# Decoder kernel on eight cores: expert weights without a ring, context in two transfers, last layer's weights prepared by GpSimd

## What was changed

- The ring of three slots goes: `gst` has a slot for every group, so no transfer waits for a slot. The low part of a unit is written into the first half of its own float32 slot; only the high parts have a tensor of their own (`ghi`).
- The context is loaded in two transfers, one for each half of the 256 features, with 4 KB in a row on each partition (before: four transfers, 1 KB in a row). The first layer runs over one half of the features for all experts, then the other.
- Gate and up weights of group g are issued ahead of the down weights of group g-1. The LoRA and bias inputs follow group 3 (before: 2), the up weights of the last layer come ahead of group 5 (before: after group 7), their scales and the down weights after group 7.
- TensorE's passes over an expert unit are high-high, high-low of the rows, then the low part of the weights, each with its own wait. Of the low parts GpSimd makes units 0, 2 and 3, VectorE the rest.
- The last layer's weights are turned by GpSimd: minus 7.5 and scaled, low parts, and the high part of the down weights. ScalarE keeps the high part of the up weights. VectorE and ScalarE lose the rest of this work.
- The split of the LoRA matrix `bw` moves from behind the last chunk to chunks 3 and 5.

```diff
...
+POOL_LOW = (0, 2, 3)
...
-        gst = sb("gst", [P, NS, 2, KB, BANK], F32)
-        gu = sb("gu", [P, 2, NG, 2, KB, BANK], F16)
+        gst = sb("gst", [P, NG, 2, KB, BANK], F32)
+        ghi = sb("ghi", [P, NG, 2, KB, BANK], F16)
...
+        g16 = gst[:, :, :, :, :].rearrange("p g a k n -> p (g a) (k n)").bitcast(F16)
+        def glo(u):
+            return g16[:, u, 0:KB * BANK].rearrange("p (k n) -> p k n", k=KB)
...
+        bs = ups[0:NPART * SLOT, 0:H + D]
+        vst = ups[:, H + D:H + 2 * D].rearrange("p (k c) -> p k c", k=KB)
+        early = part(0, KB * BANK).rearrange("p (k n) -> p k n", k=KB)
+        cw = dnw[:, :].bitcast(F16).rearrange("p (s k e d) -> p s k e d", s=2, k=KB, e=NE)
...
-            for e in range(NE):
-                sp.dma_start(ctxT[:, :, e, :], ctxT_d[:, :, e, :]).then_inc(ctx_loaded[e], 16)
+            for k in range(KB):
+                sp.dma_start(ctxT[:, k], ctxT_d[:, k]).then_inc(ctx_loaded[k], 16)
+            sp.dma_start(krow[:, :], k_d).then_inc(k_loaded, 16)
             sp.dma_start(rst[:, :, :], router_d).then_inc(router_loaded, 16)
-            sp.dma_start(krow[:, :], k_d).then_inc(k_loaded, 16)
-            for g in range(NG):
-                load_group(g)
+            sp.dma_start(gst[:, 0], gu_d[0]).then_inc(gu_loaded[0], 16)
+            for g in range(1, NG):
+                sp.dma_start(gst[:, g], gu_d[g]).then_inc(gu_loaded[g], 16)
+                sp.dma_start(wd[:, g - 1], down_d[g - 1]).then_inc(wd_loaded[g - 1], 16)
                 if g == 1:
                     sp.dma_start(vst[:, :, :], vT_d).then_inc(v_loaded, 16)
                 if g == 2:
                     sp.dma_start(sgst[:, :, :], sgu_d).then_inc(shared_loaded, 16)
                     sp.dma_start(swd[:, :], sdown_d).then_inc(shared_loaded, 16)
+                if g == 3:
                     sp.dma_start(ast[:, :, :], lora_a_d).then_inc(lora_loaded, 16)
                     sp.dma_start(bs[:, :], lora_b_d).then_inc(lora_loaded, 16)
                     sp.dma_start(bst[:, :, :], bup_d).then_inc(bias_loaded, 16)
                     sp.dma_start(bdn[:, :], bdn_d.broadcast_to([P, D])).then_inc(bias_loaded, 16)
-            sp.dma_start(upw[:, :].bitcast(I32), upq_d).then_inc(upq_loaded, 16)
+                if g == 4:
+                    sp.dma_start(upw[:, :].bitcast(I32), upq_d).then_inc(upq_loaded, 16)
+            sp.dma_start(wd[:, NG - 1], down_d[NG - 1]).then_inc(wd_loaded[NG - 1], 16)
+            sp.wait_ge(vals_ready, 1)
+            sp.wait_ge(bw_ready, 1)
             load_scales(ups, ups_d, KB, ups_loaded)
+            sp.wait_ge(y0_done, NE)
             sp.dma_start(dnw[:, :].bitcast(I32), dnq_d).then_inc(dnq_loaded, 16)
...
             def low_gu(u):
-                pool.wait_ge(early_ready, u + 1)
+                g, a = divmod(u, UNITS)
                 pool.wait_ge(gu_hi, u + 1)
-                gp.tensor_tensor(gu[:, 1, 0, u], early[u], gu[:, 0, 0, u], ALU.subtract).then_inc(first_lo, 1)
+                link(gp.tensor_scalar(gst[:, g, a], gst[:, g, a], WS, 1.0, ALU.mult, ALU.mult))
+                gp.tensor_tensor(glo(u), gst[:, g, a], ghi[:, g, a], ALU.subtract).then_inc(pool_lo, 1)
...
+            pool.wait_ge(h_ready, 1)
...
             pool.wait_ge(gu_loaded[0], 16)
-            scale_gu(0)
-            low_gu(0)
-            scale_gu(1)
+            link(gp.tensor_scalar(early, gst[:, 0, 0], WS, 1.0, ALU.mult, ALU.mult))
+            pool.wait_ge(gu_hi, 1)
+            gp.tensor_tensor(glo(0), early, ghi[:, 0, 0], ALU.subtract).then_inc(pool_lo, 1)
             deviation(1)
-            low_gu(1)
+            pool.wait_ge(h_ready, 2)
+            for u in POOL_LOW[1:]:
+                low_gu(u)
...
+            def halves(w):
+                return [w[:, H * k:H * (k + 1)] for k in range(KB)]
+            def centre(w):
+                for part_of_w in halves(w):
+                    last = gp.tensor_scalar(part_of_w, part_of_w.bitcast(I32), -7.5, WF, ALU.add, ALU.mult)
+                link(last)
+            def rescale(w, scales):
+                return [gp.tensor_tensor(a, a, b, ALU.mult) for a, b in zip(halves(w), halves(scales))]
+            def split_low(w, parts, done):
+                low = parts[:, 1].rearrange("p a n -> p (a n)")
+                high = parts[:, 0].rearrange("p a n -> p (a n)")
+                for a, b, c in zip(halves(low), halves(w), halves(high)):
+                    last = gp.tensor_tensor(a, b, c, ALU.subtract)
+                last.then_inc(done, 1)
+            pool.wait_ge(upq_loaded, 16)
+            centre(upw)
+            pool.wait_ge(ups_loaded, 16 * 2)
+            for scaled in rescale(upw, ups):
+                scaled.then_inc(up_ready, 1)
+            pool.wait_ge(dnq_loaded, 16)
+            centre(dnw)
             deviation(2)
+            pool.wait_ge(q_split, 2)
+            pool.wait_ge(up_hi, 1)
+            split_low(upw, upp, up_lo)
+            pool.wait_ge(dns_loaded, 16 * 2)
+            link(rescale(dnw, dns)[-1])
+            dn_high = dnp[:, 0].rearrange("p a n -> p (a n)")
+            for a, b in zip(halves(dn_high), halves(dnw)):
+                last = gp.tensor_copy(a, b)
+            link(last)
+            split_low(dnw, dnp, dn_lo)
...
+            PASSES = ((0, 0), (0, 1), (1, 0))
+            def up0(k, m, passes):
+                for w, r in passes:
+                    for e in (2 * m, 2 * m + 1):
+                        for f in range(KB):
+                            last = mm(bank(SCORE0[e])[:, P * f:P * (f + 1)], cw[:, w, k, e, P * f:P * (f + 1)], hT[:, r, k, :],
+                                      start=w + r + k + f == 0, stop=k == 1 and (w, r) == PASSES[-1] and f == KB - 1)
+                        if k == 1 and (w, r) == PASSES[-1]:
+                            last.then_inc(a0_done, 1)
...
-            up0(0)
-            up0(1)
-            up0(2)
-            down0(0)
-            up0(3)
-            for e in range(1, NE):
+            for m in range(2):
+                pe.wait_ge(ctx_hi, m + 1)
+                up0(0, m, PASSES[:1])
+            for m in range(2):
+                pe.wait_ge(ctx_lo, m + 1)
+                up0(0, m, PASSES[2:])
+            pe.wait_ge(hT_lo, 1)
+            for m in range(2):
+                up0(0, m, PASSES[1:2])
+            for m in range(2):
+                pe.wait_ge(ctx_hi, 2 + m + 1)
+                up0(1, m, PASSES[:2])
+                pe.wait_ge(ctx_lo, 2 + m + 1)
+                up0(1, m, PASSES[2:])
+            for e in range(NE):
                 down0(e)
...
+            def wait_high(u):
+                pe.wait_ge(gu_hi, u + 1)
+            def wait_low(u):
+                if u in POOL_LOW:
+                    pe.wait_ge(pool_lo, POOL_LOW.index(u) + 1)
+                else:
+                    pe.wait_ge(gu_lo, u - sum(p < u for p in POOL_LOW) + 1)
+            def gate_up_pass(c, a, w, r):
+                g, at, width = CHUNKS[c]
+                parts = glo(UNITS * g + a) if w else ghi[:, g, a]
+                for k in range(KB):
+                    last = mm(bank(2 * a + c % 2)[:, 0:width], hT[:, r, k, :], parts[:, k, at:at + width],
+                              start=w + r + k == 0, stop=w == 1 and k == KB - 1)
+                return last
+            def first_gate_up():
+                for a in range(2):
+                    wait_high(a)
+                    gate_up_pass(0, a, 0, 0)
+                pe.wait_ge(hT_lo, 2)
+                route()
+                for a in range(2):
+                    gate_up_pass(0, a, 0, 1)
+                for a, done in ((0, gate_done), (1, upp_done)):
+                    wait_low(a)
+                    gate_up_pass(0, a, 1, 0).then_inc(done, 1)
             def gate_up(c):
-                g, at, width = CHUNKS[c]
+                g = CHUNKS[c][0]
                 for a, done, freed in ((0, gate_done, silu_done), (1, upp_done, pw_done)):
-                    if g == 0:
-                        pe.wait_ge(first_lo, a + 1)
-                    else:
-                        pe.wait_ge(gu_lo, UNITS * (g - 1) + a + 1)
+                    wait_high(UNITS * g + a)
                     if c >= 2:
                         pe.wait_ge(freed, c - 1)
-                    for w, r in PASSES:
-                        if c == 0 and a == 0 and r:
-                            pe.wait_ge(hT_lo, 2)
-                            route()
-                        for k in range(KB):
-                            last = mm(bank(2 * a + c % 2)[:, 0:width], hT[:, r, k, :], gu[:, w, g, a, k, at:at + width],
-                                      start=w + r + k == 0, stop=r == 1 and k == KB - 1)
-                    last.then_inc(done, 1)
+                    gate_up_pass(c, a, 0, 0)
+                    gate_up_pass(c, a, 0, 1)
+                    wait_low(UNITS * g + a)
+                    gate_up_pass(c, a, 1, 0).then_inc(done, 1)
...
             turn_rows(1)
```

(98 more changed lines are left out.)

70 lines of the change are left out of this document (16 added, 54 removed).

## What the kernel has to compute

```python
def _L0_xattn_ref(hidden_states, token_ids, Wg, Wu, Wd):     # Wg = Wu = Wd = ctx, E = 4, D = F = 256
    expert_ids = jnp.minimum(tid // tokens_per_expert, E - 1)
    for e in range(E):
        g = silu(einsum('bsd,fd->bsf', hidden_states, Wg[e]))
        u = einsum('bsd,fd->bsf', hidden_states, Wu[e])
        y = einsum('bsf,df->bsd', g * u, Wd[e])
        out = where((expert_ids == e)[..., None], y, out)
    return out

def _L0_ffn_ref(x, router_w, Wg, Wu, Wd, Wsg, Wsu, Wsd, Wse):  # 64 experts, F = 64, top 8
    probs = softmax(xt @ router_w.T)
    top_w, top_i = top_k(probs, 8)
    comb[t, top_i] = top_w / sum(top_w)
    routed = sum_e comb[:, e, None] * (silu(xt @ Wg[e].T) * (xt @ Wu[e].T) @ Wd[e].T)
    shared = sigmoid(xt @ Wse.T) * (silu(xt @ Wsg.T) * (xt @ Wsu.T) @ Wsd.T)
    return routed + shared

def _L1_xattn_ref(qkv, y):                                     # 16 heads; k = v = y
    weight = softmax(einsum('bct,bcs->bts', q * scale, k * scale))
    return einsum('bts,bcs->bct', weight, v)

def _L1_ffn_ref(x1, w_up_q, w_up_scale, b_up, lora..., w_down_q, w_down_scale, b_down, ...):
    w_up = ((w_up_q - 7.5) * repeat(w_up_scale, 64, axis=1)).T    # 4-bit values, H = 1024
    x2 = relu(x1 @ w_up + b_up + x1 @ w_up_lora_a @ w_up_lora_b)
    w_down = ((w_down_q - 7.5) * repeat(w_down_scale, 64, axis=1)).T
    return x2 @ w_down + b_down + x2 @ w_down_lora_a @ w_down_lora_b

x = x + _L0_xattn_ref(layernorm(x), itok, ctx, ctx, ctx)
x = x + _L0_ffn_ref(layernorm(x), ...)
x = x + _L1_xattn_ref(layernorm(x), ctx)
x = x + _L1_ffn_ref(layernorm(x), ...)
```

## Baseline

| | us |
|---|---|
| median of 2 runs | 113.22 (112.41 to 114.03) |
| the profiled execution | 113.18, its slowest core's span 111.1 |
| spans of the eight cores | 108.5 to 111.1 |
| TensorE busy | 83.6 (75%) |
| VectorE / ScalarE / GpSimd busy | 69.2 / 54.5 / 24.0 |
| ScalarE waiting for expert weights to land | 15.2, in 8 waits |

### Profiler output for the unedited kernel

How to read it: one execution, slowest core, us unless ns; L and a number is a source line. 1 busy time by engine, 2 the same in 40 slices (tenths; PEclk the granted TensorE clock), 3 DMA queues, 4 the chain that set the end, 5 groups by cost and what they waited for, 6 DMA issues and landing times.

```text
span 111.1 us, 1478 instructions; the slowest of 8 cores (108.5 to 111.1 us)
## 1 busy us (share of the span) xinstructions
PE 83.6 (75%) x524; PEld 54.8 (49%) x524; DVE 69.2 (62%) x117; ACT 54.5 (49%) x104; POOL 24.0 (22%) x47
## 2 busy tenths in 40 slices
PE   0056998129995399999999999966079966968990
PEld 0035785014451274757667788622044723328980
DVE  3642616797791678979495027969967644962411
ACT  4232529655902885864743167154187797002400
POOL 4530469999348200000000000020000000020000
PEclk9999999995899959999999999999855589999999
DMA  3989999999999999889999999400000000000001
GB/s 54 216 106 263 314 336 335 341 310 202 237 359 417 336 314 323 333 267 299 285 249 242 223 240 199 107 21 0 0 0 0 6 0 0 0 0 0 6 0 47
DMA packets 6526, 19.41 MB, mean 175 GB/s; under 512 B 724, under 2 KB 3864, under 8 KB 5240
## 3 DMA queue, kind: packets, MB, share of 16 engines
q1 hardware_dynamic: 6376, 19.32, 61.2%
q10 hardware_dynamic: 144, 0.00, 0.1%
HBM read 19.19 MB, written 0.13 MB: 174 GB/s over the span
## 4 chain that ended last, share of the span: by engine, by line
PE 33%; issue 24%; DMA 21%; POOL 7%; DVE 6%; SPq 3%; ACT 3%; POOLq 1%; DVEq 0%; ACTq 0%
DMA gst<-gu_in 21%; PE ps L426 12%; PE ps L446 11%; POOL gu L268 4%; PE ps L565 3%; SPq L215 2%; DVE upw L810 2%; PE ps L435 2%; POOL work L262 2%; ACT gu L627 2%; PE ps L337 1%; DVE bw L888 1%; PE ps L338 1%; PE ps L339 1%; POOL rs L258 1%
## 5 line engine op out<-in xcount | busy, mean ns | idle before, releaser
L627 ACT ACTIVATE gu<-gst 128x1024 f16<-128x1024 f32 x16 | 16.8, 1053 | 15.2 <-DMA gst<-gu_in 15.2
L426 PE MATMUL ps<-gu,hT 128*128 128x512 f16 (+1 forms) x108 | 23.9, 373 | 0.5 <-ACT hT L647 0.5
L446 PE MATMUL ps<-wd,work 128*128 128x256 f32 x64 | 16.8, 411 | 0.0
L779 DVE SCALAR_TENSOR_TENSOR gu<-gst,gu 128x1024 f16<-128x1024 f32 x14 | 16.6, 1224 | 0.0
L426 PEld LDWEIGHTS ps<-gu,hT 128*128 128x128 f16 x108 | 10.7, 102 | 11.1 <-issue 2.3
L258 POOL TENSOR_TENSOR rs<-rs,power 128x1 f32<-128x1 f32 x4 | 2.3, 583 | 63.1 <-DVE rs L758 63.0
L446 PEld LDWEIGHTS ps<-wd,work 128*128 128x128 f32 x64 | 12.4, 204 | 1.9 <-ACT work L685 0.3
L516 PE MATMUL ps<-id,gu 128*128 128x128 f32 x32 | 7.7, 395 | 5.9 <-ACT gu L724 5.9
L870 DVE TENSOR_TENSOR work<-ps,comb 128x512 f32<-128x512 f32 (+1 forms) x9 | 5.7, 628 | 7.3 <-PE ps L426 7.3
L516 PEld LDWEIGHTS ps<-id,gu 128*128 128x128 f32 x32 | 5.3, 199 | 8.6 <-ACT gu L724 6.9
L351 PE MATMUL ps<-id,h 128*128 128x128 f32 x6 | 1.5, 344 | 10.4 <-DVE h L763 10.4
(11 more groups left out here) (140 smaller groups left out, 143.1 us busy)
## 6 DMA issues: line engine op xcount, KB each, us to landing
gst<-gu_in SPq DMA_DIRECT2D x8, 1024.0 KB, 11.7
wd<-down_in SPq DMA_DIRECT2D x8, 512.0 KB, 12.6
ctxT<-ctxT_in SPq DMA_DIRECT2D x4, 256.0 KB, 5.8
upw<-upq_in SPq DMA_DIRECT2D x1, 1024.0 KB, 15.2
ups<-ups_in SPq DMA_DIRECT2D x2, 512.0 KB, 16.9
dnw<-dnq_in SPq DMA_DIRECT2D x1, 1024.0 KB, 23.0
ctxT<-dns_in SPq DMA_DIRECT2D x2, 512.0 KB, 22.4
bs<-lora_b_in SPq DMA_DIRECT2D x1, 480.0 KB, 18.4
```

Source lines behind the costliest of these rows:

```text
L426: last = mm(bank(2 * a + c % 2)[:, 0:width], hT[:, r, k, :], gu[:, w, g, a, k, at:at + width], start=w + r + k == 0, stop=r == 1 and k == ...
L446: last = mm(bank(6)[:, 0:D], pT[:, c % 2, P * i:P * (i + 1)], wd[:, g, at // P + i, :], start=c == 0 and i == 0, stop=c == NCH - 1 and i = ...
L627: run(gu[:, 0, g, a], gst[:, g % NS, a], ACT.Copy, scale=WS).then_inc(gu_hi, 1)
L779: v.scalar_tensor_tensor(gu[:, 1, g, a], gst[:, g % NS, a], WS, gu[:, 0, g, a], ALU.mult, ALU.subtract).then_inc(gu_lo, 1)
```

## Timing with the edit

Slower: a run takes 3.9% more time than it did.

| | before | after |
|---|---|---|
| median time, us | 113.11 (10 runs) | 118.00 (11 runs) |
| ratio, 95% interval | | 1.039 (1.033 to 1.045) |
| profiled execution, its slowest core's span | 113.18, 111.1 | 117.23, 115.4 |
| spans of the eight cores | 108.5 to 111.1 | 112.0 to 115.4 |
| GpSimd busy | 24.0 | 55.7 |

What follows compares the result with a forecast made beforehand. Three stretches were taken to decide: transfers up to group 3, VectorE's work behind the last chunk, and the attention. 6 us at the last chunk and 2 behind it make 8: 113.2 - 8 - 2.5 = 102.7 us, between 98.5 and 107.5.

Steps and rivals of the forecast that it cites:

- the down weights land nearly in time for GpSimd's root: Last feed-forward: down weights must land before GpSimd reaches its deviation; taken as nearly in time, with no loss counted.
- heads go at about 2.2 us beside GpSimd: Attention: if each shift's small scaling waits for a GpSimd operation, heads go at about 2.2 us.
- 2.5 us of 6 are left in the attention: Attention: less VectorE work ahead of the exponentials would gain 6 us; beside GpSimd's operations only 2.5 us were counted.
- the forecast's own remark that the last shift would be no earlier than before: Attention: if each shift's scaling waits for a GpSimd operation, the last shift comes no earlier than before.
- the last chunks start 6 us earlier: Experts: chunk 3 starts some 8 us earlier, part is given back to queued transfers, and 6 us stay at the last chunk.
- the 7 us of gain forecast for it: Group 3's landing: context transfers about 3 us earlier, and some 4 us from going ahead of 1.2 MB.
- the held-up normalisation: Normalised rows before the experts: VectorE took 2.65 us instead of about 0.4 beside GpSimd's subtraction; the new order separates them.
- The wide context transfers: Start of the kernel: the context, whose last part landed at 11.07 us, should land about 3 us earlier.
- The 2 us counted for the LoRA split and the rescaling ahead of the residual sum: Behind the last chunk: VectorE leaves out the split and a 2.29 us rescaling; about 2 us lie on the path.
- The strongest way to the other side: GpSimd holds up shifts and is late for the last feed-forward, experts stay transfer-bound: 116 us; slower had chance 0.02.

## Afterwards

### Why the prediction was wrong

The prediction was 102.7 us, between 98.5 and 107.5, and faster with a chance of 0.95. The kernel took 118.0, against 113.1 before.

**Main cause, measured.** Moving the last layer's weights to GpSimd put GpSimd on the path twice. First, its product and centring of these weights, behind late transfers, stand ahead of the reciprocal root that the attention starts from: with that work cleared away (the product left out, the centring moved behind the root), the kernel took 112.66 us, 1.000 of the kernel before instead of 1.039. Second, its work beside the attention holds up the tiny scaling of each row maximum on VectorE: with that scaling folded into copies that exist anyway, the kernel took 111.63 us, 0.989 instead of 1.039. With both gone it took 107.09 us, 0.942. Up to 1.4 us of the second (8 x 0.17) is the operations' own time; the rest is hold-up. How the first divides into the late landing, the product of 4.65 us and the centring of 2.15 us was not separated; a run with the product kept and only the root put ahead of it was not made. Each of the two is as large as the whole distance to the kernel before, and together they are more than twice as large. So the change has gains, and they are outweighed. The 6 us between 0.942 and the kernel before are not all its own: the kernel before has the shift operations too, and was not run without them.

**That the down weights land nearly in time for GpSimd's root, so that nothing waits there: the step that failed most.** It was put at nothing and cost 3.9 us. The transfer waited for was another. The trace after shows GpSimd held for 21.94 us by the scales of the up weights. They share memory with the LoRA matrix, so SyncE issues them only after VectorE's split in chunk 5, at 58.16 us on a core where the transfers had stood still; they have landed by 66.6, and 4.65 and 2.15 us of GpSimd's work follow. The rows were normalised 5.9 us after the residual sum instead of 2.0. All of this could be read from the diff: two waits of SyncE in program order, and what GpSimd's program has ahead of the root. I costed GpSimd's work by when its data would land, not by what it delays. Issuing the down weights first did not mend it (116.76 us, 1.034): the scales then came behind 2 MB more.

**That heads go at about 2.2 us beside GpSimd and 2.5 us of 6 are left in the attention: right mechanism, wrong size.** The row that it rested on was a VectorE operation of 128x256 elements that took 2.65 us beside a subtraction of GpSimd. The same happens to 128x2 elements: on the slowest core the shifts took 1.14 us in the median and up to 1.68, instead of 0.17. Six of the eight took over 0.8 us; each ends within 0.03 us of the end of a GpSimd operation, 2.1 to 2.3 us after the one before it. So the forecast pace was right, and with it the forecast's own remark that the last shift would be no earlier than before; the 2.5 us were counted all the same. By the Trainium skill, page "SBUF — State Buffer", section "Who interferes with whom", such a one-source operation between SBUF operands can hold the port pair that the two engines share, and whoever issues second blocks until the first has finished. The trace agrees: a shift of 1.68 us ends within 0.03 us of GpSimd's 2.3 us product. That section also says that a reduction never contends on this chip. The trace agrees here too: 680 ns at its shortest and in the median beside GpSimd's work. From normalised rows to the reciprocal of the sums the kernel took 19.9 us, against 19.2 before, and without the shifts 15.0. On one core of the kernel with GpSimd's way cleared, GpSimd's data came late and it stood idle as the attention began: there the eight shifts took 3.0 us in all, against 8.9 to 10.2 on the other cores, and the stretch 14.1 us, against 18.7 to 20.1 (at a higher clock, 0.87 against 0.50 to 0.71 between 80 and 94 us). So nothing was left of the 6 us in this stretch, and the part behind it took 1.0 us more.

**That the last chunks start 6 us earlier: over-sized about threefold.** The kernel with GpSimd's way to the root cleared shows this best, as its transfers come in the same order and its clock was 1.00 from 50 to 60 us on all cores. Medians over the eight cores, before and in that run: group 3 landed at 34.3 and 28.3 us, close to the 7 us of gain forecast for it; but chunk 3 started at 39.8 and 36.4, 3.4 us earlier where the forecast had 8, and chunk 7 at 60.3 and 58.1, 2.2 us earlier where it had 6. The forecast added up what the transfers gain as if chunk 3 waited for nothing else. It also waits for TensorE's work on the chunks ahead of it: on core 3 after, TensorE was busy for 12.8 of the 14.6 us from its first expert pass (22.02) to chunk 3 (36.58). And that first pass came only little earlier: at 23.2 us before and 22.0 after (medians). Of the terms ahead of it, the held-up normalisation gave 1.8 us on seven cores and 2.2 on the eighth, as forecast. The wide context transfers, put at 3 us without a row, brought the last part of the context at 9.8 us instead of 10.1, and the first usable part at 8.5 instead of 4.9, since a half of the features for all experts is 0.5 MB, where one expert's matrix is 0.25. On four cores the first pass came 1.6 to 2.8 us earlier; core 3 is one of two on which it came later. Core 3 before, then after:

```profile
5.69 0.63 ACT L639 ACTIVATE gu<-ctxT 128x512 f16<-128x512 f32 x1 [3.24 <-DMA ctxT<-ctxT_in]
...
8.67 3.48 PE L370 MATMUL ps<-hT,gu 128*128 128x128 f16 x36 [2.71 <-ACT hT L647]
...
18.56 2.20 DVE L763 TENSOR_SCALAR h<-x,mv,rs 128x256 f32<-128x256 f32 x1 [0.68 <-POOL rs L258]
...
21.73 1.89 PE L426 MATMUL ps<-gu,hT 128*128 128x512 f16 x4 [0.48 <-ACT hT L647]
```

```profile
8.18 1.15 ACT L716 ACTIVATE dnw<-ctxT 128x512 f16<-128x512 f32 x2 [5.73 <-DMA ctxT<-ctxT_in]
...
9.66 5.30 PE L418 MATMUL ps<-hT,dnw 128*128 128x128 f16 x48 [3.65 <-ACT hT L724]
...
20.64 0.41 DVE L833 TENSOR_SCALAR h<-x,mv,rs 128x256 f32<-128x256 f32 x1 [0.67 <-POOL rs L270]
...
22.02 1.89 PE L483 MATMUL ps<-ghi,hT 128*128 128x512 f16 x4 [0.48 <-ACT hT L724]
```

The first high part starts at 8.18 instead of 5.69 us, and the first expert pass at 22.02 instead of 21.73; the 1.8 us saved on the held-up normalisation (2.20 to 0.41) didn't quite pay for that. Later, the up weights ahead of group 5 cost 1.6 us at the residual sum: with them behind group 7, in a kernel without the shifts and with the down weights first, it started at 65.1 us, and at 66.7 in the same kernel with them ahead of group 5. The 2 us counted for the LoRA split and the rescaling ahead of the residual sum were at most 0.8: on every core the sum began 0.84 us after the end of the last down product before, and 0.04 after. Cleared of GpSimd's wait, the rows are normalised at 69.6 us instead of 71.9 (medians): 2.3 us earlier where I had forecast 8.

**The strongest way to the other side** was named nearly as it happened, GpSimd holding up the shifts and being late, with 116 us; but GpSimd was late before the attention. (For the root of the last feed-forward it was late only on that one core with late data, by 4.59 us.) Slower was given a chance of 2%. The hold-up had a row in the prediction itself and deserved far more than that; being late was named without a row.

**Was it TensorE's clock?** Not mainly. In the profiled execution four cores ran the experts at a granted clock of 0.81 and four at 1.00 (50 to 60 us), and the residual sum starts 72 us in on the former and 67 to 69 on the latter; but the latter waited 5.6 to 6.3 us for GpSimd, and the rows were normalised at 74.2 to 77.2 on all eight. Only in the last feed-forward does 0.81 show in full: 13.2 us to the end on three of those cores, and 14.5 on the fourth, whose clock also fell to 0.50 from 99 to 101 us, instead of 12.0 on cores at 1.00. And in the five other executions of the changed kernel in which no core's mean clock was under 0.87, it took 116.6 to 118.0 us, as slow as the profiled one (117.23). In the attention the clock was 0.50 to 0.53 in the changed kernel between 80 and 94 us; without the shifts it was 0.50 from 76 to 86 us on all cores, and the stretch was 4.9 us shorter all the same.

### What to carry to other kernels

An engine with idle time isn't free: list what stands behind the new work in its program (here one operation of 0.56 us that all engines wait for), and put that work behind it. Before moving work to GpSimd beside a VectorE loop, look in the loop for one-source operations between SBUF operands, even of 128x2 elements, and fold them into operations that read PSUM or run on ScalarE. Where a buffer is shared to save room, follow the wait that this puts into the issuing queue to the last engine that depends on it.

### What was not expected of the hardware

- A VectorE operation of 128x2 elements took 1.68 us instead of 0.17 beside GpSimd's products. At most one shift ended for each operation of GpSimd, so the loop went at GpSimd's pace (2.1 to 2.3 us for products and subtractions, 1.0 for casts). An operation of 128x1 elements was not held up: on core 3 it took 0.15 us at 68.39, inside GpSimd's product, whose two halves run from 66.64 to 71.29.
- Cores of the same program and execution had different granted clocks through a long busy stretch:

```profile
50.00:60.00 10.00, 9.61 (x54) 6.47 (x53) 9.21 (x11) 5.68 (x11) 0.00 (x0) 1.00 0.37 118
```

```profile
50.00:60.00 10.00, 10.00 (x44) 6.38 (x43) 8.42 (x10) 5.53 (x10) 0.00 (x0) 0.81 0.41 141
```

  These are cores 3 and 5 after, 50 to 60 us (busy us and count of TensorE, its weight loads, VectorE, ScalarE, GpSimd; then granted clock, DMA share, GB/s): 1.00 is the level of 2.4 GHz, 0.81 lies between the two levels. TensorE had been busy throughout on core 5, and nothing in the runs here says what sets this apart. In the attention both fell to 0.50, the level of 1.2 GHz: core 3 at 73 us, in 5.2 us in which TensorE stood idle for GpSimd, and core 5 at 80 us, after 2.6 us of such idleness at 75 to 78 us. The cores of the kernel before fell to 0.50 as well, at 76 to 80 us.
